# Two-pair cross-attention and feed-forward kernel: the context laid apart from the feed-forward weights and split beside the last chunk, crossing and attention opening in another order

## The chip, the cores and the metric

The kernel runs on one core of one Trainium2 chip. The metric is the device time of one execution in microseconds. Engines: PE is TensorE, DVE VectorE, ACT ScalarE, POOL GpSimd, SP SyncE, which issues almost all DMAs.

## The reference

Four residual steps on x (4 x 512 x 512, float32), with a context of 4 x 512 x 256. `ln` is layer norm without weights.

```python
q0 = ctx @ Wq0.T + bq;  k0 = ctx @ Wk0.T + bk            # 512 x 128 each
x = x + ln(x) @ softmax(q0 @ k0.T).T                      # layer 0, attention over features
t = clip(round(w / (mean(|w|) + 1e-10)), -1, 1) * mean(|w|)
x = x + ln(x) @ t.T + b                                   # layer 0, ternary linear
q = ln(x) @ Wq; k, v = ctx @ Wk, ctx @ Wv                 # 16 heads, 8 key/value heads of 128
x = x + softmax(mask(q @ k.T / sqrt(128))) @ v @ Wo       # layer 1, attention
h = silu(ln(x) @ Wg) * (ln(x) @ Wu)                       # 512 -> 2048
x = x + keep_2_largest_of_4(h) @ Wd                       # layer 1, feed-forward
```

## The kernel before

**Batch elements in pairs.** Four batch elements go as two pairs (`PAIRS`), and both elements b = 0, 1 of a pair pass each stage together. float32 operands of the products are split in a high and a low half (`float32r`), and `three` multiplies high x high, high x low and low x high, so a product of 128 x 128 by 128 x 512 is three instructions. The high half is a copy on ACT (L884, L910, L915, L921, L926, L941, L956), the low half a subtraction from the source on DVE (L975, L1045, L1052) or on POOL (L608 the context of the second pair, L612 weights and x pieces, L617 the kept feed-forward halves). Semaphores `taken` and `full` per ring of PSUM banks tie them.

**The order is written out by hand.** `run` (L416 and on) calls for each engine the same lists of steps: `opening_order` or, for the second pair, `crossing_order`; then `first_layers_order` (both steps of layer 0 and the opening of the attention), `group_order` for the eight key/value groups (a hardware loop over two groups twice in the middle), `last_group_order`, and `mlp_order` for four chunks of the hidden width (again a loop for the middle two). An engine does of each step its own part, strictly in the order of the list. The names: CTS splits the context of an element, XS and WP a piece of x or of feed-forward weights, K0, Q0, E, RE are layer 0's keys, queries, energies and norms, AT, XM its transposes and products, ST the statistics, LN the normalisation, XT its transposes, FC the ternary product, W0_SUM the mean of |w|, Q, K, V, S, RS, T, PV, Y the attention, GU a gate and an up product, CMP and KEEP the choice of two of four on DVE (L1122 to L1150), HALVES the split of the kept values, DN a down product (L822), whose result DVE adds to x (L1093).

**Around the change.** In the last chunk of pair 0 the list ends behind KEEP of element 1 (`crossing`). `crossing_order` then splits both contexts, which lie in `area` over the gate and up weights, splits the kept values, does the four down products of element 0 (DN 0) and layer 0's K0 and Q0 of both elements of the next pair, and sets the four down products of element 1 between the energies. K0 and Q0 share the two banks of the ring `pj`, each taken until DVE has its low half (L1045). The down products have the ring `yf`, whose banks 4 and 5 the transposes AT take over. SP loads the next x only when the old one is stored. The engine of the context's low halves is chosen by the pair:

```python
elif op == "CTS":                 # in the GpSimd program, L605; VectorE has pair == 0
    if pair > 0:
```

`w0_raw` lies in `xn`; `bias0`, `mask_u8` and `wqk0_raw` have memory of their own.

## Time and profile before

| | |
|---|---|
| median of 3 runs | 1619.83 us (1619.19 to 1620.31) |
| profiled execution, its own time | 1619.53 us |
| its span | 1617.7 us |
| granted TensorE clock, mean | 0.992 |
| DVE / ACT / POOL busy | 58% / 48% / 38% |
| chain that ended last | PE 88%, DVE 4%, ACT 3%, issue 2%, POOL 2% |
| DMA | 63.78 MB, mean 39 GB/s |

The time of an execution is 1.8 us more than the span, which runs from the first to the last instruction in the trace. In the timeline a bracket behind a row holds the idle time of the engine ahead of it and what ended it; "issue" is time in which the engine waited for nothing that the profile shows. Start times are microseconds from the start of the span: pair 0 ends and pair 1 begins at about 800.

### The profile page before, as it was taken

How to read it: one execution, taken by the hardware profiler on the slowest of the kernel's cores; microseconds unless marked ns; L12 is line 12 of the kernel's file. 1: busy time of each engine (PE TensorE's matmuls, PEld its weight loads, DVE VectorE, ACT ScalarE, POOL GpSimd, SP SyncE). 2: the span in 40 equal slices, each digit the busy share in tenths (PEclk: the TensorE clock that was granted, in tenths of full speed). 3: DMA queues.
4: the chain of work that ended last, by engine and by line, in shares of the span. 5: the costliest groups of instructions: out<-in, count | busy, mean ns of one | idle time of the engine just before them, and what ended most of it. 6: DMA issues, size and time to landing. Idle time of an engine off the chain costs nothing.

```text
span 1617.7 us, 22755 instructions
## 1 busy us (share of the span) xinstructions
PE 1574.1 (97%) x7650; PEld 1301.1 (80%) x7650; DVE 945.9 (58%) x2009; ACT 771.3 (48%) x1480; POOL 610.9 (38%) x572
## 2 busy tenths in 40 slices
PE   6999999999999999999899999999999999999998
PEld 5878888888888788888777788887888887888886
DVE  6856566566566463454567666665566664634543
ACT  6565555555555442232346655554555554332321
POOL 4523323332333263353444333322333332742532
PEclk9999999999999999999999999999999999999999
DMA  4001001010001120120230000100100011211201
GB/s 177 33 16 37 30 3 35 30 36 0 30 14 40 53 79 25 54 78 1 77 132 17 14 23 30 37 1 30 36 0 30 14 45 48 78 35 44 65 0 52
DMA packets 19928, 63.78 MB, mean 39 GB/s; under 512 B 2048, under 2 KB 2560, under 8 KB 19712
## 3 DMA queue, kind: packets, MB, share of 16 engines
q1 hardware_dynamic: 19552, 61.35, 11.5%
q10 hardware_dynamic: 288, 1.31, 0.2%
q8 instruction: 48, 0.79, 0.2%
q14 instruction: 40, 0.33, 0.1%
HBM read 58.46 MB, written 4.19 MB: 39 GB/s over the span
## 4 chain that ended last, share of the span: by engine, by line
PE 88%; DVE 4%; ACT 3%; issue 2%; POOL 2%; DMA 0%; POOLq 0%; DVEq 0%; ACTq 0%
PE bank L653 58%; PE bank L785 10%; PE bank L822 10%; PE bank L672 8%; PE bank L748 1%; ACT xn L904 1%; DVE area L975 1%; POOL x L589 1%; DVE xn L1122 1%; POOL prob L601 0%; DVE prob L1065 0%; ACT area L884 0%; POOL area L617 0%; DVE x L1090 0%; DVE bn L1010 0%
## 5 line engine op out<-in xcount | busy, mean ns | idle before, releaser
L653 PE MATMUL bank<-xt,area 128*128 128x512 f32 x2304 | 538.4, 390 | 1.8 <-DVE prob L1100 1.4
L653 PE MATMUL bank<-area 128*128 128x512 f32 (+1 forms) x2160 | 530.9, 384 | 2.3 <-DVE area L975 1.4
L653 PEld LDWEIGHTS bank<-xt,area 128*128 128x128 f32 x2304 | 431.3, 188 | 93.0 <-DVE prob L1100 2.2
L653 PEld LDWEIGHTS bank<-area 128*128 128x128 f32 x2160 | 363.1, 189 | 60.3 <-DVE area L975 2.3
L601 POOL TENSOR_SCALAR prob<-prob,srec,any_valid 128x512 f32<-128x512 f32 x256 | 195.6, 769 | 473.7 <-DVE srec L1075 472.4
L975 DVE TENSOR_TENSOR area<-bank,area 128x512 fp32r<-128x512 f32 x368 | 252.7, 690 | 199.0 <-ACT area L884 183.7
L612 POOL TENSOR_TENSOR area<-raw,area 128x512 fp32r<-128x512 f32 (+2 forms) x136 | 220.1, 1638 | 192.4 <-ACT area L941 191.7
L866 ACT ACTIVATE prob<-prob,smin 128x512 f32<-128x512 f32 x256 | 185.0, 723 | 175.6 <-DVE smin L1065 175.5
L785 PE MATMUL bank<-area,v_all 128*128 128x512 f32 x768 | 218.7, 394 | 4.7 <-DVE area L975 4.7
L884 ACT ACTIVATE area<-bank 128x512 fp32r<-128x512 f32 x272 | 159.5, 589 | 116.1 <-PE bank L672 116.1
L1100 DVE TENSOR_TENSOR prob<-bank,xn 128x512 f32<-128x512 f32 x64 | 44.3, 692 | 260.9 <-ACT xn L945 258.3
L617 POOL TENSOR_TENSOR area<-prob,area 128x512 fp32r<-128x512 f32 x64 | 109.3, 1739 | 227.3 <-ACT area L956 227.3
L822 PE MATMUL bank<-area 128*128 128x512 f32 x768 | 178.0, 390 | 0.8 <-POOL area L617 0.8
L672 PE MATMUL bank<-ident,prob 128*128 128x128 f32 x1088 | 164.6, 276 | 11.2 <-POOL prob L601 4.1
L672 PEld LDWEIGHTS bank<-ident,prob 128*128 128x128 f32 x1088 | 135.5, 142 | 48.7 <-POOL prob L601 6.2
L1065 DVE CUSTOM_DVE_ANT_0 prob<-bank,mask_add 128x512 f32<-128x512 f32 x256 | 172.7, 677 | 0.7 <-PE bank L653 0.5
L785 PEld LDWEIGHTS bank<-area,v_all 128*128 128x128 f32 x768 | 142.5, 188 | 36.9 <-DVE area L975 7.3
L822 PEld LDWEIGHTS bank<-area 128*128 128x128 f32 x768 | 143.9, 188 | 32.1 <-POOL area L617 2.1
L945 ACT ACTIVATE xn<-bank 128x512 f32<-128x512 f32 x64 | 38.1, 596 | 219.4 <-PE bank L653 219.4
L1093 DVE TENSOR_TENSOR x<-bank,x 128x512 f32<-128x512 f32 x192 | 128.3, 687 | 19.8 <-PE bank L822 13.3
L1052 DVE SCALAR_TENSOR_TENSOR area<-bank,area 128x512 fp32r<-128x512 f32 x64 | 44.3, 692 | 112.5 <-ACT area L915 112.5
L915 ACT ACTIVATE area<-bank 128x512 fp32r<-128x512 f32 x96 | 57.1, 594 | 102.8 <-PE bank L653 102.8
...
## 6 DMA issues: line engine op xcount, KB each, us to landing
...
```

Source lines behind the costliest of these rows:

```text
L601: pool.tensor_scalar(prob[:, u, i, :], prob[:, u, i, :], srec[:, u, i:i + 1], any_valid[:, b:b + 1], ALU.mult, ALU.mult).then_inc(norm_don ...
L612: pool.tensor_tensor(dst[1], src, dst[0].bitcast(F32), ALU.subtract)\
L617: pool.tensor_tensor(h_t[1][:, e[1], r], h_f[:, r, :], h_t[0][:, e[1], r].bitcast(F32), ALU.subtract).then_inc(h_split, 1)
L653: last = nc.tensor.matmul(dst, w, m, start=(k, i) == (0, 0), stop=(k, i) == (len(pairs) - 1, 2))
L672: last = nc.tensor.transpose(tr_ps[n % 2][:, i * P:(i + 1) * P], src(i), ident[:, :])
L785: last = nc.tensor.matmul(o_ps[:, :], w, m, start=(j, k) == (0, 0), stop=(j, k) == (NT - 1, 2))
L822: last = nc.tensor.matmul(bank[RINGS["yf"][at["yf"] % 4]][:, :], w, v, start=(k, m) == (0, 0), stop=(k, m) == (NR - 1, 2))
L866: nc.scalar.activation(prob[:, u, i, :], prob[:, u, i, :], ACT.Exp, bias=smin[:, u, i:i + 1], scale=-1.0, accum_out=ssum[:, u, i:i + 1]).t ...
L884: nc.scalar.activation(dst[0], src, ACT.Copy).then_inc(hi_done, 1)
L975: V.tensor_tensor(dst[1], src, dst[0].bitcast(F32), ALU.subtract).then_inc(bump, amount)
L1065: V.tensor_tensor_reduce(out=prob[:, u, i, :], in0=score_ps[at["s"] % 2][:, :], in1=mask_add[:, b, :], scale=1.0, scalar=MIN_START, op0=AL ...
L1093: V.tensor_tensor(x[:, b, i, :], src, x[:, b, i, :], ALU.add).then_inc(taken[ring], 1)
```

## The change

The context gets 16 x 256 elements of `area` for itself, behind the rest; the feed-forward weights now lie over the attention's weights and keys. `wqk0_raw` moves into `prob`. `mask_u8` and `bias0` get the same bytes, so the bias is loaded once for each pair, behind a wait until the mask has been read. The steps CTS of the second pair move from the crossing into the last chunk of pair 0. The crossing does two down products, K0 and Q0, two down products, K0 and Q0, and the first down product of element 1 comes behind all four energies of element 0. In the attention opening Q(0,1) comes ahead of V(0,1). In each group the first output-weight half is split at the end of head (0,1), and a query-weight half after the first PV of head (1,0). W0_SUM uses the ring `pj` instead of `t`.

```diff
-AREA = 92 * 256
+AREA = 96 * 256
...
-        ("CTS", 0), ("CTS", 1), ("HALVES", 1), *dn[0], *k0, ("XS", 0, 0, 2), *k1, ("XS", 0, 1, 0),
-        dn[1][0], *e0, dn[1][1], r0[0], e1[0], r0[1], e1[1], r0[2], e1[2], r0[3], e1[3], ("MASK",), ("XS", 1, 0, 1), dn[1][2],
-        ("ST", 0, 0), ("ST", 0, 1), r1[0], r1[1], ("XS", 1, 1, 2), dn[1][3], ("ST", 0, 2), ("ST", 0, 3), r1[2], r1[3],
+        ("HALVES", 1), dn[0][0], dn[0][1], *k0, dn[0][2], dn[0][3], ("XS", 0, 0, 2), *k1, ("XS", 0, 1, 0),
+        *e0, dn[1][0], r0[0], e1[0], r0[1], e1[1], r0[2], e1[2], r0[3], e1[3], ("MASK",), ("XS", 1, 0, 1), dn[1][1],
+        ("ST", 0, 0), ("ST", 0, 1), r1[0], r1[1], dn[1][2], r1[2], r1[3], ("XS", 1, 1, 2), ("ST", 0, 2), ("ST", 0, 3), dn[1][3],
...
         ("WQ", 1), fc[1][1], st[1][1], fc[1][2], st[1][2], xt[0][0], xt[0][1], fc[1][3], st[1][3], xt[0][2], xt[0][3],
-        ("Q", 0, 0), ("LN", 1), ("V", 0, 0), s[0][0][0], s[0][0][1], ("V", 0, 1), xt[1][0], n[0][0][0], s[0][0][2], xt[1][1],
-        n[0][0][1], s[0][0][3], xt[1][2], n[0][0][2], ("Q", 0, 1), n[0][0][3], xt[1][3], ("V", 1, 0),
+        ("Q", 0, 0), ("LN", 1), ("V", 0, 0), s[0][0][0], s[0][0][1], ("Q", 0, 1), ("V", 0, 1), xt[1][0], n[0][0][0], s[0][0][2], xt[1][1],
+        n[0][0][1], s[0][0][3], xt[1][2], n[0][0][2], n[0][0][3], xt[1][3], ("V", 1, 0),
...
-    o += head(0, 1, (1, 0, odd), [], yp[1], yp[2], [("Q", 1, 1)], yp[3])
-    o += head(1, 0, (1, 1, odd), [("WO", 0), ("WO", 1), ("WQ", 0), ("WQ", 1)], [("K", 0)], [y[0][0]], [("Q", 0, 0)], [y[0][1]])
+    o += head(0, 1, (1, 0, odd), [], yp[1], yp[2], [("Q", 1, 1)], [*yp[3], ("WO", 0)])
+    o += head(1, 0, (1, 1, odd), [("WO", 1), ("WQ", 0)], [("WQ", 1), ("K", 0)], [y[0][0]], [("Q", 0, 0)], [y[0][1]])
     o += head(1, 1, (0, 0, odd), [], v0[0], [y[0][2]], [("Q", 0, 1)], [*v0[1], y[0][3]])
...
-    o += [gu[1][0], down[0], *ahead[0], gu[1][1], down[1], *ahead[1], gu[1][2], ("CMP", 1, 1), *ahead[2], gu[1][3],
+    ctx = [[("CTS", b)] if crossing else [] for b in (0, 1)]
+    o += [gu[1][0], down[0], *ahead[0], gu[1][1], down[1], *ahead[1], *ctx[0], gu[1][2], ("CMP", 1, 1), *ahead[2], *ctx[1], gu[1][3],
           ("CMP", 1, 2), ("KEEP", 1)]
     if crossing:
         return o
...
+    "W0_ABS": {"total": 1}, "W0_SUM": {"pj": 1, "step": 2}, "TERNARY": {"step": 1, "tern": 1},
     "WK": {"hi": 1, "w": 1, "qk": 16}, "WV": {"hi": 1, "w": 1, "vl": 16}, "WQ": {"hi": 1, "w": 1},
     "XT": {"t": 1, "hi": 1}, "AT": {"t": 1, "hi": 1}, "T": {"t": 1, "hi": 1},
     "V": {"t": 1, "hi": 1}, "K0": {"pj": 1, "hi": 1}, "Q0": {"pj": 1, "hi": 1}, "K": {"pj": 1, "hi": 1},
...
+            pass
+        mask_u8 = sb("mask_u8", [P, 4, S], U8)[:, 0:2]
         mask_add = sb("mask_add", [P, 2, S])
-        mask_u8 = sb("mask_u8", [P, 2, S], U8)
         any_valid = sb("any_valid", [P, 2])
         small = sb("small", [P, 8])
         nbq, bk = small[:, 0:1], small[:, 7:8]
@@ -293,7 +295,6 @@
         v_all = sb("v_all", [P, 2, 2, NT * 2 * DH], F32R)
...
         xt = sb("xt", [P, 2, 2, KD, S], F32R)
...
-        ctx_t, at = half_views(0, 2, KC, S)
-        q0, k0_at = half_views(at, 2, S)
-        k0, att_at = half_views(k0_at, 2, S)
-        att0, at1 = half_views(att_at, NT, S)
-        att1, l0_end = half_views(at1, NT, S)
+        mlp_end = 80 * 256
+        ctx_t, at = half_views(mlp_end, 2, KC, S)
+        assert at == AREA
+
+        att0, at = half_views(0, NT, S)
+        att1, att_end = half_views(at, NT, S)
         att_t = [att0, att1]
+        q0, at = half_views(mlp_end - 16 * 256, 2, S)
+        k0, at = half_views(at, 2, S)
+        assert at == mlp_end
+
+        q_t, at = half_views(0, 2, HPG, S)
+        o_t, at = half_views(at, 2, HPG, S)
+        p_t, at = half_views(at, 2, S)
+        wo, wgu_at = half_views(at, HPG, D)
+        wk, at = half_views(wgu_at, KC, DH)
+        wv, at = half_views(at, KC, 2 * DH)
+        k_t, at = half_views(at, 2, S)
...
         wq, at = half_views(at, KD, HPG * DH)
-        wk, at = half_views(at, KC, DH)
-        k_t, _ = half_views(att_at - 2 * S, 2, S, low=l0_end)
-        assert at <= att_at - 2 * S
-        q_t, at = half_views(att_at, 2, HPG, S)
-        o_t, at = half_views(at, 2, HPG, S)
-        assert at == l0_end
-        wv, at = half_views(at + 2 * S, KC, 2 * DH)
+        assert at <= mlp_end
         v_s = [v_all[:, :, k] for k in range(2)]
-        wo, at = half_views(at, HPG, D)
-        p_t, at = half_views(at, 2, S)
-        assert at <= AREA
-
-        wgu, at = half_views(0, 2 * KD, CHUNK)
-        assert at == att_at
-        wd, at = half_views(at, NR, D)
+
+        wd, at = half_views(0, NR, D)
         h_t, at = half_views(at, 2, NR, S)
-        assert at <= AREA
+        assert at == wgu_at
+        wgu, at = half_views(wgu_at, 2 * KD, CHUNK)
+        assert at == mlp_end
...
+        wqk0_raw = prob[:, 1, NT - 1].rearrange("p (m c n) -> p m c n", m=2, c=KC)
...
                     load_xt(pair, 1, 0, 1)
                     sp.wait_ge(piece_split, 1)
                     load_xt(pair, 1, 1, 2)
-                    sp.dma_start(bias0[:, :], b0_in.rearrange("(a n) -> a n", a=1).to_broadcast([P, D]))\
-                        .then_inc(bias_landed, 16)
                 else:
...
                     sp.wait_ge(ctx_split, (2 * pair + 1) * KC)
                     load_xt(pair, 0, 1, 0)
+                    sp.wait_ge(ctx_split, (2 * pair + 2) * KC)
+                    load_xt(pair, 1, 0, 1)
                     for half in range(2):
                         store_x(pair - 1, 0, half)
                     sp.wait_ge(stored[0], 32 * pair)
                     load_x(pair, 0)
-                    sp.wait_ge(ctx_split, (2 * pair + 2) * KC)
-                    load_xt(pair, 1, 0, 1)
                     sp.wait_ge(piece_split, base + 1)
                     load_xt(pair, 1, 1, 2)
                     for half in range(2):
                         store_x(pair - 1, 1, half)
                     sp.wait_ge(stored[1], 32 * pair)
                     load_x(pair, 1)
+                sp.wait_ge(mask_read, pair + 1)
+                sp.dma_start(bias0[:, :], b0_in.rearrange("(a n) -> a n", a=1).to_broadcast([P, D]))\
+                    .then_inc(bias_landed, 16)
                 sp.wait_ge(piece_split, base + 3)
                 load_qk(0, 0)
...
-                        pool.wait_ge(bias_landed, 16)
+                        pool.wait_ge(bias_landed, 16 * pair + 16)
...
-                        claim("t", at["t"])
-                        nc.tensor.matmul(tr_ps[at["t"] % 2][:, 0:1], ones[:, :], total, start=True, stop=True)\
-                            .then_inc(full["t"], 1)
+                        claim("pj", at["pj"])
+                        nc.tensor.matmul(proj_ps[at["pj"] % 2][:, 0:1], ones[:, :], total, start=True, stop=True)\
+                            .then_inc(full["pj"], 1)
...
-                        V.tensor_reduce(any_valid[:, :], mask_u8[:, :, :], AX_X, ALU.max).then_inc(dve_step, 1)
-                        dve.wait_ge(dve_step, cnt.value("step", at["step"] + 2))
+                        V.tensor_reduce(any_valid[:, :], mask_u8[:, :, :], AX_X, ALU.max).then_inc(mask_read, 1)
+                        dve.wait_ge(dve_step, cnt.value("step", at["step"] + 1))
+                        dve.wait_ge(mask_read, pair + 1)
...
-                        V.tensor_scalar(ncut, cut, -1.0, None, ALU.mult).then_inc(taken["t"], 1)
-                        made["cuts"] = at["t"]
+                        V.tensor_scalar(ncut, cut, -1.0, None, ALU.mult).then_inc(taken["pj"], 1)
+                        made["cuts"] = at["pj"]
```

TensorE at the crossing, behind the last gate and up products (`wqk` is K0 and Q0, `area` at L822, in the changed kernel L828, a down product, `area` at L653 or L659 an energy). Before:

```order
L822 MATMUL bank<-area 128x512 x48
L653 MATMUL bank<-area,wqk 128x512 x24
L822 MATMUL bank<-area 128x512 x12
L653 MATMUL bank<-area 128x512 x12
L822 MATMUL bank<-area 128x512 x12
L653 MATMUL bank<-area 128x512 x12
L822 MATMUL bank<-area 128x512 x24
L672 MATMUL bank<-ident,prob 128x128 x16
```

and now:

```order
L828 MATMUL bank<-area 128x512 x24
L659 MATMUL bank<-area,wqk 128x512 x12
L828 MATMUL bank<-area 128x512 x24
L659 MATMUL bank<-area,wqk 128x512 x12
L659 MATMUL bank<-area 128x512 x12
L828 MATMUL bank<-area 128x512 x12
L659 MATMUL bank<-area 128x512 x12
L828 MATMUL bank<-area 128x512 x36
L678 MATMUL bank<-ident,prob 128x128 x16
```

The second K0 and Q0 keep 48 down instructions and 12 others ahead of them, but two of the four down products stand between; the down product between K0 and the energies went behind the first four energies.

VectorE in the last chunk of pair 0 and at the crossing (`prob<-bank,xn` is the product with the SiLU, `xn` the comparisons, `area<-raw,area` a low half of the context, `area<-bank,small,area` one of K0 or Q0, `x<-bank,x` the sum of a down product). Before:

```order
L1100 TENSOR_TENSOR prob<-bank,xn 128x512 x3
L1122 TENSOR_TENSOR xn<-prob 128x512
L1100 TENSOR_TENSOR prob<-bank,xn 128x512
L1122 TENSOR_TENSOR xn<-prob 128x1024
```

```order
L1150 SCALAR_TENSOR_TENSOR prob<-xn,prob 128x512 x2
L1093 TENSOR_TENSOR x<-bank,x 128x512 x4
L1045 SCALAR_TENSOR_TENSOR area<-bank,small,area 128x512 x4
L1093 TENSOR_TENSOR x<-bank,x 128x512
L1058 TENSOR_REDUCE smin<-bank 128x1 x4
```

and now:

```order
L1107 TENSOR_TENSOR prob<-bank,xn 128x512 x2
L981 TENSOR_TENSOR area<-raw,area 128x512 x2
L1107 TENSOR_TENSOR prob<-bank,xn 128x512
L1129 TENSOR_TENSOR xn<-prob 128x512
L981 TENSOR_TENSOR area<-raw,area 128x512 x2
L1107 TENSOR_TENSOR prob<-bank,xn 128x512
L1129 TENSOR_TENSOR xn<-prob 128x1024
```

```order
L1157 SCALAR_TENSOR_TENSOR prob<-xn,prob 128x512 x2
L1100 TENSOR_TENSOR x<-bank,x 128x512 x2
L1052 SCALAR_TENSOR_TENSOR area<-bank,small,area 128x512 x2
L1100 TENSOR_TENSOR x<-bank,x 128x512 x2
L1052 SCALAR_TENSOR_TENSOR area<-bank,small,area 128x512 x2
L1065 TENSOR_REDUCE smin<-bank 128x1 x4
```

The four low halves are new on VectorE (the step now runs while `pair` is 0), and GpSimd's four are gone. The first two low halves of K0 and Q0 stand behind two sums instead of four.

ScalarE from the end of a head (0,1) to the third transpose of head (1,0) in the attention (L941, now L947, splits weights, L884, now L890, copies a transpose or V, L921 and L927 copy the end of PV). Before:

```order
L921 ACTIVATE area<-bank 128x512
L884 ACTIVATE area<-bank 128x512 x2
L866 ACTIVATE prob,ssum<-prob,smin 128x512
L941 ACTIVATE area<-raw 128x512
L866 ACTIVATE prob,ssum<-prob,smin 128x512
L941 ACTIVATE area<-raw 128x512 x3
L884 ACTIVATE area<-bank 128x512
```

and now:

```order
L927 ACTIVATE area<-bank 128x512
L947 ACTIVATE area<-raw 128x512
L890 ACTIVATE area<-bank 128x512 x2
L872 ACTIVATE prob,ssum<-prob,smin 128x512
L947 ACTIVATE area<-raw 128x512
L872 ACTIVATE prob,ssum<-prob,smin 128x512
L947 ACTIVATE area<-raw 128x512
L890 ACTIVATE area<-bank 128x512
L947 ACTIVATE area<-raw 128x512
```

One weight half stands ahead of the copies of the first two transposes, and the third transpose's copy has three halves ahead of it where it had four, and the fourth half behind it.

## Rows read from the trace of the kernel before

**Rows 1.** The page: busy time of TensorE over the span.
```profile
PE 1574.1 (97%) x7650; PEld 1301.1 (80%) x7650; DVE 945.9 (58%) x2009; ACT 771.3 (48%) x1480; POOL 610.9 (38%) x572
```

**Rows 2.** Windows: stretch, length, busy us (instructions) by engine, granted clock, DMA share, GB/s.
```profile
128.00:450.00 322.00, 322.00 (x1665) 269.50 (x1664) 200.64 (x482) 177.35 (x372) 106.05 (x123) 1.00 0.08 25
803.80:808.40 4.60, 4.58 (x13) 3.65 (x13) 1.32 (x2) 0.69 (x1) 2.06 (x1) 0.59 0.63 179
```

**Rows 3.** Timeline of the crossing, PE: start us, us, what [idle before <-releaser].
```profile
795.37 2.88 PE L653 MATMUL bank<-area,wqk 128*128 128x512 f32 x12
...
803.82 4.74 PE L653 MATMUL bank<-area,wqk 128*128 128x512 f32 x12 [5.57 <-issue]
...
825.73 1.06 PE L672 MATMUL bank<-ident,prob 128*128 128x128 f32 x8 [0.83 <-POOL prob L598]
```

**Rows 4.** Timeline of the crossing, DVE, POOL and ACT.
```profile
785.39 0.69 DVE L1100 TENSOR_TENSOR prob<-bank,xn 128x512 f32<-128x512 f32 x1 [4.15 <-ACT xn L945]
...
787.35 7.11 POOL L608 TENSOR_TENSOR area<-raw,area 128x512 fp32r<-128x512 f32 x4 [9.00 <-ACT area L926]
...
787.59 1.52 DVE L1127 TENSOR_TENSOR xn<-xn 128x512 bf16<-128x512 bf16 x1
...
798.32 2.35 DVE L1150 SCALAR_TENSOR_TENSOR prob<-xn,prob 128x512 f32<-128x512 bf16 x2
...
800.59 2.47 DVE L1093 TENSOR_TENSOR x<-bank,x 128x512 f32<-128x512 f32 x4
...
801.23 1.25 ACT L910 ACTIVATE area<-bank,small 128x512 fp32r<-128x512 f32 x2
...
802.98 1.39 DVE L1045 SCALAR_TENSOR_TENSOR area<-bank,small,area 128x512 fp32r<-128x512 f32 x2
```

**Rows 5.** Timeline of the last chunk of the second pair, DVE: no crossing follows.
```profile
1590.85 0.69 DVE L1100 TENSOR_TENSOR prob<-bank,xn 128x512 f32<-128x512 f32 x1 [4.15 <-ACT xn L945]
...
1593.06 0.42 DVE L1127 TENSOR_TENSOR xn<-xn 128x512 bf16<-128x512 bf16 x1
...
1598.40 1.29 DVE L1150 SCALAR_TENSOR_TENSOR prob<-xn,prob 128x512 f32<-128x512 bf16 x2
```

**Rows 6.** Timeline: DVE's context splits at the start; the last chunk before the crossing.
```profile
6.56 2.50 DVE L975 TENSOR_TENSOR area<-raw,area 128x512 fp32r<-128x512 f32 x4
...
775.95 2.40 POOL L612 TENSOR_TENSOR area<-raw,area 128x1024 fp32r<-128x1024 f32 x1 [3.57 <-ACT area L941]
...
779.95 0.69 DVE L1100 TENSOR_TENSOR prob<-bank,xn 128x512 f32<-128x512 f32 x1 [4.75 <-ACT xn L945]
```

**Rows 7.** Timeline of the start, PE: the transposes behind the mean of the weights.
```profile
38.44 0.66 PE L672 MATMUL bank<-ident,prob 128*128 128x128 f32 x4 [0.99 <-DVE small L1030]
```

**Rows 8.** Timeline of the second pair's attention opening, PE.
```profile
887.37 0.63 PE L672 MATMUL bank<-ident,xn 128*128 128x128 f32 x4 [0.30 <-DVE v_all L975]
...
889.93 0.66 PE L672 MATMUL bank<-ident,xn 128*128 128x128 f32 x4 [1.10 <-DVE v_all L975]
...
896.95 0.66 PE L672 MATMUL bank<-ident,prob 128*128 128x128 f32 x4 [0.57 <-POOL prob L601]
```

**Rows 9.** Timeline of the first pair's attention, opening of a head (1, 0).
```profile
176.35 0.69 DVE L975 TENSOR_TENSOR area<-bank,area 128x512 fp32r<-128x512 f32 x1 [0.38 <-ACT area L884]
...
177.36 0.85 PE L785 MATMUL bank<-area,v_all 128*128 128x512 f32 x3
```

**Rows 10.** Timeline, DVE, and chain of waits (start us, us, what), both pairs.
```profile
1122.53 0.69 DVE L975 TENSOR_TENSOR area<-bank,area 128x512 fp32r<-128x512 f32 x1 [4.63 <-issue]
...
315.38 2.82 PE bank L653 x18
...
324.78 2.13 PE bank L653 x15
...
1114.34 2.84 PE bank L653 x18
...
1130.26 2.13 PE bank L653 x15
```

14 lines of the change are left out of this document (6 added, 8 removed).

## Prediction

> **What bounds the kernel now.** I read the page first: TensorE is busy for 1574.1 us of a span of 1617.7 [rows 1], so 43.6 us are open to any change that only moves work. The windows then say where they are not: through the first pair's attention TensorE is busy for all 322.00 of 322.00 us [rows 2]. A wait removed there is worth nothing; one added there costs its full length. So I went to TensorE's own timeline and looked for rows with idle time in brackets.
>
> The largest is the crossing from pair 0 to pair 1. K0 and Q0 of batch element 0 (12 products) start at 795.37, and those of element 1 at 803.82 after 5.57 us of nothing [rows 3]. They then take 4.74 us where the 12 before took 2.88: the granted clock in that stretch is 0.59, the lower of the two levels (1.2 instead of 2.4 GHz), after those 5.57 us without work [rows 2, 3]. What TensorE waits for is the bank of the first K0, which VectorE frees with L1045 at 802.98 [rows 4]. VectorE gets there so late because of the two-of-four selection: from the product with the SiLU at 785.39 to the last kept quarter at 800.67 it takes 15.28 us, and four evacuations (2.47) stand ahead of L1045. The same instructions at the end of pair 1, where no context is split, run from 1590.85 to 1599.69: 8.84 us [rows 5]. The difference is GpSimd's split of the two contexts, 7.11 us beginning at 787.35: beside it L1127 takes 1.52 instead of the 0.42 per operation that it takes alone [rows 4, 5].
>
> **1. Context split beside the last chunk.** Four copies on ScalarE and four subtractions move ahead of the third and fourth gate/up products of batch element 1. One detail is easily missed: the branch that picks the engine asks for the pair, and the step now runs while the pair is still 0, so the subtractions go to VectorE and GpSimd has none. On VectorE four such subtractions took 2.50 us [rows 6], two per step. It has room: it was idle for 4.75 and 4.15 us before the two products [rows 4, 6]. The first step may have to wait while GpSimd splits a weight piece until 778.35 [rows 6]; 1.25 us more is 779.60, before VectorE is wanted at 779.95. The second comes behind the first comparison and ends some 2.5 us before 785.39. Cost: 0, hidden by that idle time; without it, at most 2.50.
> The Trainium skill, "SBUF — State Buffer", section "Who interferes with whom", speaks against this placing: a VectorE instruction with two SBUF inputs (these subtractions) and a GpSimd instruction reading SBUF exclude each other for a whole instruction. By that rule the first subtraction starts at 778.35 at best, as in the bound above, and the sum is unchanged.
>
> **2. The crossing in another order.** TensorE now does two down products (24), K0/Q0 of element 0, the other two (24), then K0/Q0 of element 1. That is the same work ahead of the second K0, so it arrives there at 798.25 as before. With a selection of 8.84 us VectorE is through at 794.23, does two evacuations (half of 2.47) and the first L1045 (0.75), and the bank is free at about 796.4 [rows 4, 5]. ScalarE copies the last kept half some 0.6 us behind the selection, then does L910 (two in 1.25), which also ends in time. 1.9 us of slack: the wait of 5.57 goes, and with it the slow clock (4.74 less 2.88: 1.86). Gain 7.4.
> What is late next: element 1's K0/Q0 share banks with the third and fourth E products, and the down product that stood between them (2.72 us) is now behind. After Q0 there come ScalarE 0.69 and VectorE 0.75 with their hops, some 1.75 us, and two E products cover 1.37 [rows 4]. I take 0.4. At the far end VectorE has mask, statistics and reciprocals ahead of the last down evacuation, whose bank the layer-0 transposes want (idle 0.83 there today [rows 3], and I leave it). I take 0.3 for the queue, half an evacuation. Sum for the crossing: **-6.7**; bounds -8.2 (the 0.83 goes too, nothing comes) and -5.3 (the two new waits three times as long).
>
> **3. SP and the shared bytes.** The mask lies over the bias, so the bias is loaded once per pair and only after the mask was read: a wait on SP with the first attention weights queued behind it. In pair 0 SP stands right after it at a wait for an x piece that is split later than the mask is read; in pair 1 it is one issue more in SP's queue. The weights are wanted only behind the second LayerNorm. One more load of the bias: 0. The second element's x piece is now loaded ahead of two stores, since its slot is free earlier: 0. Biases land long before GpSimd adds them.
>
> **4. Mean of the ternary weights in the other bank ring.** A transpose waited 0.99 us for L1030, which sat on its bank [rows 7]; it no longer shares that bank. VectorE has to follow with what lies behind, so **-0.9**; bounds 0 and -1.0. Pair 0 only.
>
> **5. Q(0,1) ahead of V(0,1).** In the attention opening TensorE waits 0.30 and 1.10 for the V evacuations and 0.57 for the norm, 1.97 in all, and the same within 0.01 in the other pair [rows 8]. Followed through, V(0,1) now comes 2.7 us later, but ScalarE and VectorE must take Q first and are nearly full there; the wait at the second transpose stays near 1.0 and the one behind it moves to the bank of the fourth transpose. I take -0.3 per pair, **-0.6**; bounds -3.9 (all of it) and +0.6.
>
> **6. Output and query weights split earlier.** The first output-weight half is split by ScalarE at the end of head (0,1), behind a wait for the last Y product, and so stands ahead of the copy of the next head's first transpose. It holds that copy up by about 0.13 us. VectorE ends the other half at 177.04 and TensorE wants it at 177.36 [rows 9]: 0.3 us of slack. 0; the bound is 0.13 in each of the 12 heads that have such a Y, +1.6.
>
> **Sum.** -6.7 - 0.9 - 0.6 = -8.2. The profiled execution took 1619.53, and 1611.3 is left. The median of the runs is 0.30 above the profiled one: **1611.6**. Own bounds of this case: -13.1 (1606.7) and -3.1 (1616.7).
>
> **The rivals.**
> *A, the gap stays.* If the selection still takes 15.28 us (the slowness is not GpSimd's context split, or the new subtractions slide into it because a context lands late), L1045 is done at about 802.7 and TensorE waits 4.5 of the 5.57 and still drops in clock. Gain 1.0 - 0.7 + 0.9 + 0.6 = 1.8: 1618.0. Against it stand rows 5, where nothing but the split differs. 0.09.
> *B, a stall that depends on where the code lies.* At 1122.53 VectorE comes out of 4.63 us in which it waited for nothing but issue, just behind the jump back of pair 1's attention loop. The chain prices it: from piece 315.38 to 324.78 pair 0 takes 9.40 us, pair 1 from 1114.34 to 1130.26 15.92, so 6.52 us for the same work [rows 10]. Pair 0's loop has none. The change puts four more VectorE instructions ahead of pair 1's loop and none ahead of pair 0's. If that moves the loop out of the bad place, 6.5 go in addition: 1605.1. One of two equal loops has the stall, so the place decides, but a shift of four instructions is little beside a loop body of 274: 0.13. *The same mechanism the other way*, a second stall: 1618.1, 0.04.
> The Trainium skill, "Runtime: NRT & Kernel Launch", section "Instruction fetch mechanics", has a mechanism: code comes in blocks of 256 instructions, two are held, and a taken branch out of them stalls. By that rule, the trace agrees so far as one of two equal loops stalls. As an estimate from that page's figures, a body of 274 touches three blocks at 18 of 256 places, and a shift of four leaves 4 of those 18: about 0.2 for B, and no chance for a second stall.
> *C, slower: the output-weight split blocks the transposes.* Place: the opening of head (1,0), ScalarE. Should the wait for Y and the split put the copy of the first transpose back by more than its 0.3 us of slack, TensorE pays the rest 12 times where it has nothing idle [rows 2, 9]. It decides from 0.68 us paid per head (8.2/12), a copy 1.0 us late; at 0.95 per head it is +11.4: 1623.0. For it: the split waits for a product that TensorE has just issued. Against: the split is 0.6 us and the Y ends before the transpose does. 0.04.
>
> **How the numbers follow.** My forecast has 0.70, A 0.09, B 0.13, the second stall 0.04, C 0.04. A measurement of this kernel tells 0.2% (3.2 us) from no change, so faster means below 1616.6: forecast and B, 0.83. A and the second stall fall within 0.2%: 0.13. Slower: 0.04. The range takes in B and most of my own case: 1604.5 to 1615.5. A, C and the second stall are left out, with the outermost of the bounds.
>
> **What would show it.** Right: on TensorE no row with idle time ahead of the second K0/Q0, its 12 products in 2.9 us; VectorE's selection near 8.8 us; L612 or L608 absent from GpSimd there; a wait near 0.4 inside the E products; the transposes of layer 0 some 6.7 us earlier; the wait of 0.99 gone; 1.0 to 1.7 us still idle in each attention opening; attention windows full. Wrong: a selection of 12 us or more (A), idle time of TensorE in each head (1,0) (C), or an issue wait of VectorE missing or doubled (B).

## The result, and the profile after

The changed kernel takes 1602.51 us (median of 4 runs, 1601.54 to 1602.98), the kernel before 1619.51 beside it (4 runs, 1617.36 to 1620.31). The ratio is 0.9899, 95% interval 0.9887 to 0.9911: faster by 1.0%, 17.0 us, where 8.2 were forecast and the range ended at 1604.5.

The page of the changed kernel, busy time and what the throttle granted (before: [rows 1]):

```profile
span 1601.2 us, 22756 instructions
PE 1569.1 (98%) x7650; PEld 1296.8 (81%) x7650; DVE 943.7 (59%) x2013; ACT 771.4 (48%) x1480; POOL 605.9 (38%) x568
PEclk9999999999999999999999999999999999999999
```

TensorE's timeline of the crossing, changed kernel (start us, us, what, idle time in brackets; before: [rows 3]):

```profile
788.75 2.88 PE L659 MATMUL bank<-area,wqk 128*128 128x512 f32 x12
791.47 5.60 PE L828 MATMUL bank<-area 128*128 128x512 f32 x24
796.91 2.88 PE L659 MATMUL bank<-area,wqk 128*128 128x512 f32 x12
799.63 1.52 PE L659 MATMUL bank<-area 128*128 128x512 f32 x6
801.42 1.66 PE L659 MATMUL bank<-area 128*128 128x512 f32 x6 [0.27 <-DVE area L1052]
...
817.50 1.06 PE L678 MATMUL bank<-ident,prob 128*128 128x128 f32 x8 [0.83 <-POOL prob L604]
819.60 1.25 PE L678 MATMUL bank<-ident,prob 128*128 128x128 f32 x8 [1.04 <-DVE area L981]
820.61 5.74 PE L659 MATMUL bank<-area,xt 128*128 128x512 f32 x24
```

Both K0/Q0 groups take 2.88 us; the wait of 5.57 and the slow 4.74 are gone. One of the two new waits I foresaw is there, 0.27 for the 0.4 I gave it; the 0.83 ahead of the transposes stayed as it was, so the 0.3 for the other did not come.

VectorE ahead of it and in it, with GpSimd's row beside the first subtractions, changed kernel, timeline (before: [rows 4]):

```profile
774.77 2.40 POOL L618 TENSOR_TENSOR area<-raw,area 128x1024 fp32r<-128x1024 f32 x1 [3.57 <-ACT area L947]
775.25 3.08 DVE L981 TENSOR_TENSOR area<-raw,area 128x512 fp32r<-128x512 f32 x2 [1.22 <-ACT area L932]
778.77 0.69 DVE L1107 TENSOR_TENSOR prob<-bank,xn 128x512 f32<-128x512 f32 x1 [0.44 <-ACT xn L951]
...
779.98 1.29 DVE L981 TENSOR_TENSOR area<-raw,area 128x512 fp32r<-128x512 f32 x2
784.21 0.69 DVE L1107 TENSOR_TENSOR prob<-bank,xn 128x512 f32<-128x512 f32 x1 [2.95 <-ACT xn L951]
...
786.41 0.42 DVE L1134 TENSOR_TENSOR xn<-xn 128x512 bf16<-128x512 bf16 x1
...
791.76 1.29 DVE L1157 SCALAR_TENSOR_TENSOR prob<-xn,prob 128x512 f32<-128x512 bf16 x2
792.97 1.28 DVE L1100 TENSOR_TENSOR x<-bank,x 128x512 f32<-128x512 f32 x2
794.33 1.41 DVE L1052 SCALAR_TENSOR_TENSOR area<-bank,small,area 128x512 fp32r<-128x512 f32 x2
```

The selection runs from 784.21 to 793.05, 8.84 us as it does alone [rows 5]. The context's subtractions stand in idle time. Two of them took 3.08 us beside GpSimd's split of a weight piece and the other two 1.29, and VectorE still had 0.44 and 2.95 to spare. Taken singly, the first of the two has 2.48 and ends at 777.73, 0.56 us behind the end of GpSimd's row (777.17); the second has its ordinary 0.68.

**Where the time went.** Each profile is divided at three places of the chain of waits: A, the down products of the first feed-forward chunk; B, the normalisation behind layer 0 of pair 1; C, the last down products. Chain of waits, before and then after (start us, us, what):

```profile
588.81 10.88 PE bank L822 x48
847.31 2.94 ACT xn L904 x4
1604.62 9.15 PE bank L822 x39
```
```profile
587.63 10.88 PE bank L828 x48
837.64 2.94 ACT xn L910 x4
1588.02 9.16 PE bank L828 x39
```

| | up to A | A to B (crossing) | B to C (attention and feed-forward of pair 1) |
|---|---|---|---|
| before | 588.81 | 258.50 | 757.31 |
| after | 587.63 | 250.01 | 750.38 |
| gained | 1.18 | 8.49 | 6.93 |
| forecast | 1.2 | 6.7 | 0.3 |

That the first column comes out as forecast is in part luck: the first row of the first LayerNorm in the chain stands at 48.06 in run 2 below and at 50.27 in run 8, two kernels that are the same up to there. The columns behind it do not contain that spread: A to B is 249.92 to 250.08 us in six kernels with the split in the last chunk.

The third column is where the forecast fell: the chain of pair 1's loop and VectorE's row at its jump back, changed kernel, which answer to [rows 10]:

```profile
1104.23 2.82 PE bank L659 x18
...
1113.62 2.12 PE bank L659 x15
```
```profile
1108.16 0.69 DVE L981 TENSOR_TENSOR area<-bank,area 128x512 fp32r<-128x512 f32 x1 [0.38 <-ACT area L890]
```

From 1104.23 to 1113.62 are 9.39 us, where it was 15.92: the stall of rival B is gone. The second column is 1.8 above its forecast. TensorE's windows of the kernel before show a second drop of the granted clock, which the prediction does not contain (stretch, length, busy us, clock, DMA share, GB/s), and its timeline what it cost:

```profile
825.70:829.30 3.60, 2.50 (x16) 0.83 0.40 148
829.30:833.00 3.70, 3.70 (x14) 0.71 0.37 119
```
```profile
827.86 1.82 PE L672 MATMUL bank<-ident,prob 128*128 128x128 f32 x8 [1.06 <-DVE area L975]
829.33 6.72 PE L653 MATMUL bank<-area,xt 128*128 128x512 f32 x24
```

In the changed kernel the same stretch of the program stands at full clock:

```profile
817.50:821.00 3.50, 2.46 (x18) 1.00 0.42 154
821.00:826.20 5.20, 5.20 (x25) 1.00 0.64 210
```

The transposes behind it take 1.25 instead of 1.82 and the 24 products 5.74 instead of 6.72, although the two small waits ahead (0.83 and 1.04) are as long as they were (0.83 and 1.06). From the first transposes to B the crossing takes 20.14 us instead of 21.58: 1.44 of the 8.49.

### The profile page after: what moved, and what is told of

Same layout as the page of the kernel before. It is cut to its first block, busy times and chain, and to the rows that moved or that the text cites. A ratio compares the mean times of both kernels' runs of the same rounds, so it can differ in the third digit from the quotient of the medians.

```text
span 1601.2 us, 22756 instructions
## 1 busy us (share of the span) xinstructions
PE 1569.1 (98%) x7650; PEld 1296.8 (81%) x7650; DVE 943.7 (59%) x2013; ACT 771.4 (48%) x1480; POOL 605.9 (38%) x568
## 4 chain that ended last, share of the span: by engine, by line
PE 88%; DVE 5%; ACT 3%; POOL 2%; issue 1%; DMA 0%; POOLq 0%; DVEq 0%; ACTq 0%
PE bank L659 59%; PE bank L791 11%; PE bank L828 10%; PE bank L678 8%; PE bank L754 1%; ACT xn L910 1%; POOL x L595 1%; DVE prob L1072 1%; DVE area L981 1%; DVE xn L1129 1%; ACT area L890 0%; POOL prob L607 0%; ACT prob L872 0%; POOL area L623 0%; ACT v_all L890 0%
## 5 line engine op out<-in xcount | busy, mean ns | idle before, releaser
L659 PE MATMUL bank<-xt,area 128*128 128x512 f32 x2304 | 538.0, 390 | 1.8 <-DVE prob L1107 1.4
L659 PE MATMUL bank<-area 128*128 128x512 f32 (+1 forms) x2160 | 530.2, 383 | 3.9 <-DVE area L981 1.4
L659 PEld LDWEIGHTS bank<-xt,area 128*128 128x128 f32 x2304 | 431.5, 188 | 92.8 <-DVE prob L1107 2.2
L659 PEld LDWEIGHTS bank<-area 128*128 128x128 f32 x2160 | 361.9, 189 | 62.3 <-DVE area L981 2.3
L890 ACT ACTIVATE area<-bank 128x512 fp32r<-128x512 f32 x272 | 159.4, 589 | 99.6 <-PE bank L678 99.5
L623 POOL TENSOR_TENSOR area<-prob,area 128x512 fp32r<-128x512 f32 x64 | 110.7, 1758 | 237.5 <-ACT area L962 237.5
L828 PE MATMUL bank<-area 128*128 128x512 f32 x768 | 178.0, 390 | 0.8 <-POOL area L623 0.8
L828 PEld LDWEIGHTS bank<-area 128*128 128x128 f32 x768 | 143.9, 188 | 32.1 <-POOL area L623 2.1
L1100 DVE TENSOR_TENSOR x<-bank,x 128x512 f32<-128x512 f32 x192 | 128.5, 687 | 19.7 <-PE bank L828 13.3
L947 ACT ACTIVATE area<-raw 128x512 fp32r<-128x512 f32 (+2 forms) x136 | 99.9, 748 | 25.3 <-DMA raw<-in_L_ffn_w_gate_up 14.3
```

The costliest lines, as they stand in the source:

```text
L623: pool.tensor_tensor(h_t[1][:, e[1], r], h_f[:, r, :], h_t[0][:, e[1], r].bitcast(F32), ALU.subtract).then_inc(h_split, 1)
L659: last = nc.tensor.matmul(dst, w, m, start=(k, i) == (0, 0), stop=(k, i) == (len(pairs) - 1, 2))
L828: last = nc.tensor.matmul(bank[RINGS["yf"][at["yf"] % 4]][:, :], w, v, start=(k, m) == (0, 0), stop=(k, m) == (NR - 1, 2))
L890: nc.scalar.activation(dst[0], src, ACT.Copy).then_inc(hi_done, 1)
L1100: V.tensor_tensor(x[:, b, i, :], src, x[:, b, i, :], ALU.add).then_inc(taken[ring], 1)
```

## The experiments

The runs are called by the numbers of this section. The theory after the result: VectorE's issue wait depends on where the code of pair 1's loop lies, and four more instructions moved it out; the rest is worth what the forecast said, with a second drop of the clock that followed from the first. The rival: the wait has its cause in memory or in the work around it, and the new layout took it away. In what follows "idle" is VectorE's time between L1093 (L1100 in the changed kernel) and the subtraction behind pair 1's jump back; 0.38 of it is an ordinary wait for ScalarE.

**1. Four more instructions in the kernel before**, at the crossing, and nothing else (6 runs, 9 of the kernel before):

```diff
+                    if op == "CTS" and e[1] == 0 and pair > 0:
+                        for col in range(11, 15):
+                            V.memset(marks[:, col:col + 1], 0.0)
```

> The kernel before with four one-column memsets more on VectorE at the crossing, so that the second pair's attention loop stands four instructions later in its program, as in the changed kernel, and nothing else. If the 4.63 us stall of VectorE behind that loop's jump back depends on where the code lies: the stall is gone, the piece that took 15.92 us in the chain takes about 9.4, and the time falls by 6.5 us, to about 1613.0. If it depended on when the jump back happens relative to other engines or transfers: the stall stays and the time is that of before within 1 us.

Measured: 1612.70 against 1617.72, ratio 0.9967 (0.9955 to 0.998). The crossing keeps its wait and its slow products, and the row behind the jump back reads:

```profile
1118.66 0.69 DVE L975 TENSOR_TENSOR area<-bank,area 128x512 fp32r<-128x512 f32 x1 [0.37 <-ACT area L884]
```

A to B is 258.30, as before; B to C is 751.18 instead of 757.31. The memory, the orders and the data are the old ones, so the rival falls. The medians differ by 5.0, the profiles by 6.1 from B to C: the nine runs of the kernel before spread from 1615.55 (mean granted clock 0.996) to 1619.81 (0.992), and its kept profile (1619.53, clock 0.992) is of the slow end.

**2. The changed kernel with those four instructions taken away again**, by giving the context's subtractions to GpSimd (the second hunk is in its program, the third in VectorE's):

```diff
-    ctx = [[("CTS", b)] if crossing else [] for b in (0, 1)]
+    ctx = [[("CTS", b, 1)] if crossing else [] for b in (0, 1)]
...
-                        if pair > 0:
+                        if len(e) > 2:
...
-                        if pair == 0:
+                        if len(e) == 2:
```

> The changed kernel with the context's low halves of the second pair on GpSimd, still in the last chunk, so VectorE has four instructions fewer ahead of the second pair's loop (as before the change). Code-place theory: the stall of some 4.6 us is back and the time is 1602.5 + 6.5 = 1609.0. Timing theory: no stall, 1602.5. Both: the two-of-four selection stays at 8.8 us, since GpSimd's four subtractions (about 1.25 us each) end before it begins.

Measured: 1608.02, ratio to before 0.9942 (0.9926 to 0.9959). A to B is 250.02, as in the changed kernel; B to C is 756.40, 6.02 more. VectorE's row:

```profile
1110.88 0.69 DVE L981 TENSOR_TENSOR area<-bank,area 128x512 fp32r<-128x512 f32 x1 [4.72 <-issue]
```

The stall is back with all of the new memory in place. The run also shows that the context's split costs TensorE nothing on either engine once it is away from the selection.

**3. The changed kernel with the split at the crossing again**, on GpSimd, and four memsets to keep VectorE's count:

```diff
-        ("HALVES", 1), dn[0][0], dn[0][1], *k0, dn[0][2], dn[0][3], ("XS", 0, 0, 2), *k1, ("XS", 0, 1, 0),
+        ("CTS", 0), ("CTS", 1), ("HALVES", 1), dn[0][0], dn[0][1], *k0, dn[0][2], dn[0][3], ("XS", 0, 0, 2), *k1, ("XS", 0, 1, 0),
...
-    ctx = [[("CTS", b)] if crossing else [] for b in (0, 1)]
+    ctx = [[("CTS", b)] if crossing and False else [] for b in (0, 1)]
```

> The changed kernel, but with both contexts split at the crossing by ScalarE and GpSimd as before, in the new order of the crossing; four memsets keep VectorE's program as long. If GpSimd's split is what slows the selection: it takes about 15 us again, TensorE waits about 4.5 us ahead of the second K0, its 12 products run at the low clock, and the layer-0 transposes stand some 6 us later against the start of the crossing. If the new order alone removed the wait: they stand as in the changed kernel. No fetch stall in either case by the code-place theory.

Measured: 1608.86, one execution; the selection takes 15.26 us. TensorE at the crossing:

```profile
800.13 5.46 PE L659 MATMUL bank<-area,wqk 128*128 128x512 f32 x12 [4.51 <-issue]
...
825.42 1.25 PE L678 MATMUL bank<-ident,prob 128*128 128x128 f32 x8 [1.04 <-DVE area L981]
826.43 5.74 PE L659 MATMUL bank<-area,xt 128*128 128x512 f32 x24
```

A to B is 257.29, 7.28 over the changed kernel; B to C 750.44, without the stall. The new order alone shortens the wait from 5.57 to 4.51, as rival A had it. And the second drop of the clock did not come, though the first did (5.46 for the 12 products): it is no plain consequence of the first.

Where the 6.4 us of the slow selection lie can be read operation by operation, and it is the same in the kernel before and here. In the kernel before four operations (L1127, L1122, L1132, L1133) are longer by 1.10, 1.09, 0.98 and 1.08, 4.25 in all, beside the four subtractions of the context's split. Two more (L1143 and the L1150 behind it) are longer by 1.09 and 1.05 beside L617, GpSimd's split of the kept values, which starts at 796.49. In the changed kernel that split (L623) starts at the same point of the selection, at 791.04, but there GpSimd is the one held up: its first row has 3.17 us instead of 1.30, and VectorE loses nothing. So moving the context's split gave back both parts; why L617 gets in between only where the context's split went before it, no run here shows.

**4. The old order with the split in the last chunk:**

```diff
-        ("HALVES", 1), dn[0][0], dn[0][1], *k0, dn[0][2], dn[0][3], ("XS", 0, 0, 2), *k1, ("XS", 0, 1, 0),
+        ("HALVES", 1), *dn[0], *k0, ("XS", 0, 0, 2), *k1, ("XS", 0, 1, 0),
...
```

> The changed kernel with the old order at the crossing, the contexts still split in the last chunk. If the split's placing is worth nearly all: TensorE has no wait ahead of the second K0 or one under 0.5 us (four sums stand ahead of the first low half, 1.2 us later than now, against 0.7 to 1.9 us of slack), the wait of 0.27 inside the energies is gone, and the transposes stand within 0.5 us of the changed kernel's. If the order is needed: a wait of 1 us or more ahead of the second K0.

Measured: 1602.66, one execution; A to B 250.08, 0.07 over the changed kernel. A wait of 0.31 takes the place of the 0.27:

```profile
796.83 3.00 PE L659 MATMUL bank<-area,wqk 128*128 128x512 f32 x12 [0.31 <-issue]
```

So the place of the split is worth the crossing's gain, and the new order adds nothing that can be told once the split is away.

**5. Two more instructions in the kernel before**, to find the edge of the bad place (`range(11, 13)`).

> The kernel before with two memsets more on VectorE ahead of the second pair's loop. The first experiments showed the stall at 0 and not at 4. Code-place theory: the stall is there whole (4.6 us on VectorE, 6.3 to 6.5 us in the end) or gone whole, nothing between, since a loop either reaches over an edge of a block of code or does not. A theory of timing in which each memset shifts VectorE a little would give a stall of another length.

Measured: 1610.68, one execution; idle 0.38, B to C 750.62. A to B is 256.72, shorter than before by 1.78: here the second drop of the clock is missing (24 products in 5.71 us), with nothing at the crossing changed but two memsets. Of the twelve profiles with the old crossing it is the only one without, so the rest of the program does not fix whether that drop comes.

**6. WO and WQ at their old places** in the changed kernel:

```diff
-    o += head(0, 1, (1, 0, odd), [], yp[1], yp[2], [("Q", 1, 1)], [*yp[3], ("WO", 0)])
-    o += head(1, 0, (1, 1, odd), [("WO", 1), ("WQ", 0)], [("WQ", 1), ("K", 0)], [y[0][0]], [("Q", 0, 0)], [y[0][1]])
+    o += head(0, 1, (1, 0, odd), [], yp[1], yp[2], [("Q", 1, 1)], yp[3])
+    o += head(1, 0, (1, 1, odd), [("WO", 0), ("WO", 1), ("WQ", 0), ("WQ", 1)], [("K", 0)], [y[0][0]], [("Q", 0, 0)], [y[0][1]])
```

> The changed kernel with output and query weights split at the old places. Cover theory (TensorE has 0.3 us of slack behind the first transpose and the split costs it 0.13): the attention from the first to the last landmark is as long as in the changed kernel within 0.2 us, and TensorE shows no wait there in either. If the new place costs: this one is shorter by up to 1.6 us; if it helped: longer.

Measured: 1603.19, one execution; A to C 1000.50 against 1000.39, and no new wait. The move is worth nothing that can be told: six kernels that differ only in idle VectorE instructions and have no stall differ by 0.56 from B to C alone (table below).

**7. Q(0,1) at its old place** behind the second norm of the opening:

> The changed kernel with Q(0,1) at its old place. The traces give 0.3 (first pair) and 0.45 us (second) for its move; so from the third LayerNorm of layer 0 to the attention's first full stretch this kernel takes 0.3 to 0.45 us more per pair, with waits of 0.30, 1.10 and 0.57 us back. If those gains came from elsewhere: no difference.

Measured: 1604.07, one execution. From the third LayerNorm of the opening to the attention it takes 20.68 us instead of 20.23 in pair 0 and 20.66 instead of 20.22 in pair 1: 0.45 and 0.44. B to C is 751.04 instead of 750.38, 0.66, of which 0.2 is within what equal stretches differ by. In the changed kernel TensorE's timeline of pair 1's opening shows 1.26 idle where it was 1.97 [rows 8]:

```profile
881.52 0.66 PE L678 MATMUL bank<-ident,xn 128*128 128x128 f32 x4 [0.28 <-DVE v_all L981]
...
883.59 0.66 PE L678 MATMUL bank<-ident,xn 128*128 128x128 f32 x4 [0.28 <-DVE xt L981]
884.95 1.66 PE L659 MATMUL bank<-area 128*128 128x256 f32 x12 [0.70 <-DVE xt L981]
```

**8. Going further: down products spread between the energies**, so that VectorE's evacuations end earlier and the 0.83 ahead of the transposes goes:

```diff
-        *e0, dn[1][0], r0[0], e1[0], r0[1], e1[1], r0[2], e1[2], r0[3], e1[3], ("MASK",), ("XS", 1, 0, 1), dn[1][1],
-        ("ST", 0, 0), ("ST", 0, 1), r1[0], r1[1], dn[1][2], r1[2], r1[3], ("XS", 1, 1, 2), ("ST", 0, 2), ("ST", 0, 3), dn[1][3],
+        *e0, dn[1][0], r0[0], e1[0], r0[1], e1[1], r0[2], r0[3], dn[1][1], ("MASK",), ("XS", 1, 0, 1), dn[1][2],
+        ("ST", 0, 0), ("ST", 0, 1), r1[0], r1[1], dn[1][3], e1[2], e1[3], ("XS", 1, 1, 2), ("ST", 0, 2), ("ST", 0, 3), r1[2], r1[3],
```

> The changed kernel with another order at the crossing: the last two down products come before the last two energies of element 1, so VectorE's evacuation of the last one lies beside two energies instead of ahead of the layer-0 transposes, which want its bank. If that evacuation is what TensorE waits for in the 0.83 us (the profile names GpSimd's norm): the wait is gone or under 0.2 and the time is 0.8 us lower, 1601.7. If the norm was the cause: 0.83 or more stays. Against both: the norms of element 1 come later, and a wait ahead of its transposes could take the gain back.

Measured: 1604.88 (4 runs, 1604.09 to 1605.98), ratio to before 0.9913 (0.9896 to 0.993). All four lie above the four of the changed kernel, but they were not taken beside them, and the intervals of the two ratios overlap; that it is slower is read from A to B below. The 0.83 is gone and a longer wait stands behind it:

```profile
816.85 1.07 PE L678 MATMUL bank<-ident,prob 128*128 128x128 f32 x8
821.03 1.26 PE L678 MATMUL bank<-ident,prob 128*128 128x128 f32 x8 [3.12 <-DVE area L981]
822.05 7.32 PE L659 MATMUL bank<-area,xt 128*128 128x512 f32 x24
```

A to B is 252.75, 2.74 more: 2.08 of idle time more at the second transposes less the 0.83 saved at the first, and 1.58 because the clock drops behind it (24 products in 7.32 instead of 5.74). ScalarE now has the last exponentials ahead of the copies of the transposes. What the 0.83 was can be said: in the changed kernel GpSimd's last norm ends at 816.72, VectorE's last evacuation, whose bank the transposes want, at 817.40, and the transposes start at 817.50. It was the bank, and not the norm that the bracket names.

**9 to 17. Where is the bad place?** Kernels of before with N more VectorE instructions ahead of pair 1's loop. One is added at the crossing, as in run 1; the larger numbers are spread over the eight gate-and-up steps of pair 0's last chunk, where VectorE has room, with two at the crossing besides for 130 and 258. For 248, 31 in each of the eight:

```diff
+                    if place in gus:
+                        for col in range(31):
+                            V.memset(scratch[:, 31 * gus.index(place) + col:31 * gus.index(place) + col + 1], 0.0)
```

> The kernel before with one more VectorE instruction (a memset of one column) between the crossing and pair 1's attention loop, to find from which shift on VectorE's issue wait of 4.63 us behind the jump back at 1122.53 is gone. Two more took it away whole; none leaves it whole. Theory: the wait is there or not there as a whole, so the interval from the first feed-forward chunk's last matmuls (588.81 before) to the last's (1604.62) is either 1015.8 or some 6.3 to 8.5 shorter (1007.3 to 1009.5), and this run says on which side one instruction falls. Rival: the wait shrinks in parts with each instruction; then about half of it, 2 to 3 us, stands in the row and some 3 us in the interval.

> The kernel before with 240 more memsets of one column each on VectorE, 30 beside each of the eight gate-and-up steps of pair 0's last feed-forward chunk, where VectorE has room: pair 1's attention loop then starts 240 instructions later. Theory of blocks (instructions come in blocks of 256 and what decides is where the loop lies against them): the same as a shift by 16 less than none, so it tells how far the bad places reach on the other side; the issue wait of over 4 us is back if they reach 16 instructions, and it is gone if they are fewer. Rival, a threshold (the loop only had to start far enough behind something once): no wait, and the interval from the first chunk's last matmuls to the last's some 6.3 to 8.5 us shorter than 1015.8.

> As the one with 240, but 248 more memsets, 31 beside each of the eight steps. Theory of blocks: the same as a shift by 8 less than none; by the estimate of the prediction, in which 18 of 256 places are bad and the kernel before stands at one edge of them (two more instructions took the wait away), the issue wait of over 4 us is back here, and the interval from the first chunk's last matmuls to the last's is 1015.8 within 1.5. Rival, a threshold: no wait, interval 1007.3 to 1009.5. If the wait is away here, either the period is not 256 or the bad places reach less than eight instructions.

With 240 and 248 a third thing came, which their expectations did not have: an idle time between the two. The places 128 to 258 ask for the period, 120 and 130 whether it is 128:

> The kernel before with 128 more VectorE memsets, 16 beside each gate-and-up step of pair 0's last feed-forward chunk, so that pair 1's attention loop starts half a block of 256 later. Period of 256, bad places near the kernel before's own and a few below it: no idle time without a visible cause behind the loop's jump back, and the interval from the first chunk's last matmuls to the last's 1007.3 to 1009.5. Rival (the 2.4 us seen at +240 and +248 comes from the many memsets themselves, not from the place): a wait of 2 to 2.5 us here too, interval near 1011.5.

> As the one with 128, with 192 memsets, 24 beside each step. Period of 256 with bad places reaching 16 below the kernel before's place but not 64: no wait, interval 1007.3 to 1009.5. If the shorter wait of 2.4 us is here too, its bad places reach at least 64 instructions; if it is at 128 too, the memsets themselves are suspect.

> As the one with 128, with 256 memsets, 32 beside each step: the loop lies at the same place against blocks of 256 as in the kernel before. Period of 256: the wait of 4.63 us is back whole, and the interval is 1015.8 within 1.5. Rival, another period or a threshold: the wait is as at +240 and +248 (2.4 us, interval 1011.5), or gone (1007.3 to 1009.5).

> As the one with 256, with the two memsets at the crossing besides: 258 more, the place of the run with two more, one block on. Period of 256: no wait, interval 1007.3 to 1009.5, although the run with 256 has it. Rival (another period): both runs show the same wait, whatever it is.

> The kernel before with 120 more VectorE memsets, 15 beside each gate-and-up step of pair 0's last feed-forward chunk. So far the extra wait behind the jump back was 4.6 to 4.8 us at shifts of 0, 128 and 256, about 2 us at 240 and 248, none at 1, 2, 4, 192 and 258. Period of 128: here, at 8 below 128, the shorter wait of about 2 us, VectorE's row at about 1120.4 and the interval from the first chunk's last matmuls to the last's near 1011.4, as at 248. Rival, a period of 256 in which the bad place at 128 is another one: whatever it is, it need not be the short wait; none (interval 1009) or the whole one (interval 1015).

> The kernel before with 130 more VectorE instructions: the 128 memsets in the last feed-forward chunk, and two at the crossing. Period of 128: none of the wait, as at 2 and at 258, interval 1009 within 0.5. Rival, a period of 256 with a bad place of its own around 128: the wait of 4.7 us stays, interval about 1014.8.

VectorE's rows behind the jump back, timelines of 128, of 240 (with ScalarE's row that it is put down to), of 256 and of 258:

```profile
1122.20 0.69 DVE L976 TENSOR_TENSOR area<-bank,area 128x512 fp32r<-128x512 f32 x1 [4.75 <-issue]
```
```profile
1117.38 0.60 ACT L885 ACTIVATE area<-bank 128x512 fp32r<-128x512 f32 x1 [1.23 <-PE bank L673]
...
1120.01 0.69 DVE L976 TENSOR_TENSOR area<-bank,area 128x512 fp32r<-128x512 f32 x1 [2.37 <-ACT area L885]
```
```profile
1122.75 0.69 DVE L976 TENSOR_TENSOR area<-bank,area 128x512 fp32r<-128x512 f32 x1 [4.58 <-issue]
```
```profile
1117.62 0.69 DVE L976 TENSOR_TENSOR area<-bank,area 128x512 fp32r<-128x512 f32 x1 [0.38 <-ACT area L885]
```

| instructions more | idle, us | B to C, us | time of the run, us |
|---|---|---|---|
| 0 (before) | 4.63 | 757.31 | 1619.53 |
| 1 | 0.38 | 750.90 | 1613.25 |
| 2 | 0.38 | 750.62 | 1610.68 |
| 4 | 0.37 | 751.18 | 1613.62 |
| 120 | 2.33 | 752.92 | 1616.30 |
| 128 | 4.75 | 756.64 | 1618.42 |
| 130 | 0.38 | 750.82 | 1613.30 |
| 192 | 0.38 | 750.63 | 1612.58 |
| 240 | 2.37 | 753.39 | 1615.27 |
| 248 | 2.39 | 753.02 | 1615.25 |
| 256 | 4.58 | 757.43 | 1619.95 |
| 258 | 0.38 | 750.90 | 1612.47 |

One instruction more takes the whole stall away. It is back whole at 128 and at 256, and gone again two behind each, so bad places lie 128 apart; not 64, for at 192 there is none. At 8 and 16 ahead of such a place (120, 240, 248) a shorter stall stands, some 2.0 us over the ordinary 0.38. The trace puts that one down to ScalarE, but the copy had ended at 1117.98 and VectorE began at 1120.01. The same work in the clean kernels has 0.38 there, so I take it for an issue wait too. The six clean kernels take 750.84 us from B to C on average; the whole stall costs 5.8 to 6.6 more for 4.2 to 4.4 of idle time, the shorter one 2.1 to 2.6. What comes on top of the idle time goes with the clock, which falls behind the whole stall: TensorE's windows of the kernel before, up to the end of the stall and behind it:

```profile
1110.00:1122.40 12.40, 9.44 (x52) 0.97 0.00 1
1122.40:1131.00 8.60, 7.72 (x28) 0.65 0.00 1
```

By the Trainium skill, "Runtime: NRT & Kernel Launch", section "Instruction fetch mechanics", code is fetched in blocks of 256 instructions and a taken branch out of the two held blocks stalls. That a taken branch stalls by its place agrees with these runs. A period of 256 alone would have left 128 clean, which it was not (4.75); whether the period is 128, or a block of 256 has two bad places 128 apart, no run here tells. The expectation for 128 had no stall, or the short one; it was the whole one. What fits is the length: if the places between those tried are bad too, the bad stretch goes from 16 ahead of the kernel before's own place (240) up to that place, at least 17 places, and the prediction's estimate had 18. The kernel before would then stand on the last one.

**18. W0_SUM in the old ring** (`"W0_SUM": {"t": 1, "step": 2}` in the changed kernel).

> The changed kernel with the sum of layer 0's scale in the ring of the transposes again, as before. By the prediction this is worth 0.9 us: the wait of 0.99 us of the eight transposes at 38.44 is back, and what follows comes 0.9 us later up to the second LayerNorm, while the interval from the first feed-forward chunk's last matmuls to the last's stays at 1000.39 within 0.3. Rival: the wait is back but other work gives it back before the attention loop; then what lies between the first LayerNorm's transposes and the second LayerNorm is as long as in the changed kernel within 0.3.

Measured: 1604.38, one execution. TensorE's timeline at the start of the changed kernel, and of this run:

```profile
37.19 1.07 PE L678 MATMUL bank<-ident,prob 128*128 128x128 f32 x8
38.02 3.02 PE L659 MATMUL bank<-area,xt 128*128 128x512 f32 x12
```
```profile
38.59 0.66 PE L678 MATMUL bank<-ident,prob 128*128 128x128 f32 x4 [0.74 <-DVE small L1037]
39.00 3.00 PE L659 MATMUL bank<-area,xt 128*128 128x512 f32 x12
```

Measured from the 24 products ahead (29.64 and 29.74), the 12 products start 8.38 and 9.26 us later: 0.88; the wait itself is 0.74, not 0.99. A to C is 1000.61, 0.22 over the changed kernel, inside the 0.3 named.

## Why the prediction was wrong

**The failed step is rival B: left out of the sum, with a chance of 0.13 for a wrong reason, and with a range that ended at its price.** Its mechanism, place and price were right: a stall at pair 1's jump back, moved by four VectorE instructions, 6.52 us by the chain; measured 6.13 (run 1), 6.02 (run 2) and 6.4 of the 6.93 here. The reason for 0.13 was "a shift of four instructions is little beside a loop body of 274". The length of the body is the wrong measure. What counts is how far the place is from the end of the bad stretch, and the runs show an edge between 0 and 1: one instruction was enough. That it was so near is chance. The prediction's own estimate by the length of the stretch, 4 places of 18, would have given some 0.2, so B would have been a rival and not the forecast by that too. The range was too narrow beside it: it ended at 1604.5, only 0.6 below B's own 1605.1, although the bounds of the other terms reached 4.9 below their values. B alone, or the larger crossing alone, would have stayed inside; both together ended 2.6 below B's time and 2.0 below the range.

**The term that was mis-sized is the crossing**, 8.49 for 6.7. Its parts: the wait and the slow products 7.4, right to 0.1 (12 products 2.88, no wait); the new waits 0.27 instead of 0.7; and 1.44 from the second drop of the granted clock at 825.7 to 833.0, which the step did not contain. The windows would have shown it: the clock was read behind the large wait only, and the 0.83 and its neighbour were taken for their length alone. That the changed kernel keeps the clock there was not foreseen, and run 5, which keeps it with the old crossing, makes these 1.44 in part luck.

Right, point by point:
- *The selection* went from 15.28 to 8.84 us as GpSimd left it (runs 2 and 3 bracket this: with GpSimd splitting in the last chunk no loss, with GpSimd splitting at the crossing all of it). The reason was right for two thirds: 4.25 us stood beside the context's split, and 2.15 beside GpSimd's split of the kept values. That split runs in pair 1's last chunk too, but there it is GpSimd that is held up (3.17 for its first row at 1597.68), so the difference to rows 5 had two causes and not one. Rival A's wait was borne out by run 3, 4.51 for the 4.5 named; its time cannot be compared, for run 3 has no stall.
- *The context's subtractions on VectorE*: 0. The two beside GpSimd took 3.08, ended at 778.33, and VectorE was not late. By the rule of the Trainium skill ("SBUF — State Buffer", section "Who interferes with whom") the two engines' instructions exclude each other, so that the first subtraction would do its work only behind GpSimd's 2.40 us. The trace agrees. Its row starts at 775.25, inside GpSimd's, but has 2.48 us and ends at 777.73, 0.56 behind GpSimd's end: the row holds the time of waiting too. From GpSimd's end to the end of both subtractions are 1.16 us, for the 1.25 of the prediction.
- *W0_SUM*: 0.9 forecast, 0.88 (run 18). *Q(0,1)*: 0.3 per pair forecast, 0.45 and 0.44 by run 7. *WO and WQ*: 0 forecast, 0.11 (run 6). So rival C, slower, had nothing behind it.

**The books.** 1.18 up to A (W0_SUM 0.9, Q(0,1) 0.45, and the opening, which differs by up to 2.2 between executions that have the same code there), 7.05 and 1.44 at the crossing, 6.4 (the stall) and 0.5 (Q(0,1)) behind it: 16.6, as between the starts of the last down products, 1604.62 and 1588.02.

**What stays open.** Most of the runs have one execution, and they are compared by stretches of their traces. Why the clock drops a second time in eleven of twelve profiles with the old crossing, not in run 5 nor in run 3, and in none of the six profiles whose crossing has neither the large wait nor run 8's. Why the stall has two lengths. Why GpSimd's split of the kept values slows VectorE in one kernel and is itself held up in the other. The places here are counted from the kernel before; where they lie against the engine's own blocks of code is not known. The bias in SP's queue was not tried alone. Whether any other jump back can be made to stall was not tried.
